# Cross attention with a routed FFN on one core: value blocks packed to 103x32, the attention result turned after the products, and the first layernorm's rows of batches 1 to 3 written by GpSimd

## The chip, the core and the metric

The kernel runs on one core of a Trainium2 chip: TensorE (PE in the rows, its weight loads PEld), VectorE (DVE), ScalarE (ACT), GpSimd (POOL) and SyncE (SP), each with its own instruction stream worked off in order and tied to the others by semaphores. The metric is the device time of one execution in microseconds (us).

## What is computed

```
x = x + xattn(layernorm(x), ctx)      # x: 4 x 512 x 128, ctx: 4 x 77 x 128, 16 heads of 8
x = x + ffn(layernorm(x))             # 8 experts 128->512->128, top 2 of 9 router columns
xattn: q,k,v = y@Wq+bq, ctx@Wk+bk, ctx@Wv+bv; w = softmax(where(mask, -inf, q k^T / sqrt(8)))
       attn = w @ v;  return attn @ Wo + bo
ffn:   probs = softmax(y @ router_w + router_b); gates = the two largest
       out = sum_e gates[e] * gelu(y @ w1[e]) @ w2[e] + gates[8] * y
```

## The kernel before

Everything is float32. The 2048 tokens are 16 tiles of 128 rows, four to a batch. Attention takes one **step** per tile (`step(kind, n, t)`, tile i = 4n + t), written once for each engine; the router of batch n-1 is spread over the steps of batch n. A tile's scores (`scores`, L779) are four matmuls of 32 rows into the four banks of `ps_s`, 308 columns each (4 heads x 77 keys). VectorE takes the row maxima per head (L1071) and subtracts them (L1075) in two halves of 616 columns; ScalarE takes the exponential (`ex`, L658). TensorE turns `ex` in ten 128x128 blocks (L803), ScalarE copies them out of PSUM in three pieces (`exT`, L546), and ten matmuls with `exT` as weights and the value blocks `vbd` of 99 columns as the moving side (L812) give the tokens' unnormalised result together with its denominators. `weigh` (L1092, L1093) divides, `attn_t` turns the result, `project` multiplies by Wo, `residual` (L1083) adds the input, and two statistics operations (L1086, L1087) follow.

The first layernorm's rows of batch n+1 (`xn_sb`, one buffer for four tiles) are made by ScalarE in `store_xn` (L564), in the first step of batch n; TensorE turns them in the second step (`fill_xn`, L738) and makes the batch's queries in the fourth (`fill_q`, L744). The router of batch n-1: `refine2` (VectorE, step 1 of batch n), `norm2` (ScalarE) and `fill_x2n` (TensorE), `logits` (L853), `choose` (L1103 to L1116), `ranks`, and `place` (L1125 to L1137), which gives the slots. GpSimd then scatters the batch's rows to their slots by eight indirect DMAs (`send`, L473) and does four small pieces of the gated sum (`identity`, L484 to L492). After the last batch GpSimd sends the batches 2, 3a and 3b (8, 6 and 2 DMAs) one behind another, the tables of the FFN are read, and the FFN runs over 39 tiles of gathered rows. PSUM tiles `ps_t` are handed between TensorE and ScalarE by numbered fills: a fill waits until the one two numbers earlier has been copied out.

GpSimd's queue around the change, in its own words:

```
            stage_k(1)
            for n in range(1, B - 1):
                stage_k(n + 1)
                prepare(n - 1)
                send(n - 1)
                identity(n - 1)
```

Of the kernel before, what the change touches and what calls it, by code (L numbers as in the profile page):

```python
# [32 lines left out]
def build(nc, x, ctx_in, mask, wq, bq, wk, bk, wv, bv, wo, bo, wr, rb, w1, w2, out, slots, pairs):  # L33
# [12 lines left out]
    NCH = -(-HK // P)  # L46
    HKP = NCH * P
    G = 4
    HG = H // G
    GK = HG * NK  # L50
    FC = F // P
# [12 lines left out]
    PIECES = [(0, 3), (3, 7), (7, NCH)]  # L64
    assert NCH - 7 <= 4
    NH3 = 3
    head0 = [min(P * c // NK, H - NH3) for c in range(NCH)]
    VB = B * NH3 * (DH + 1)
    VC = 11 * (DH + 1)

    es = ExitStack()
    with es:
# [18 lines left out]

        vbd = sb("vbd", [P, B, NCH, VC])
        v_sb = sb("v_sb", [NK, B, H, DH + 1])
        repeat = sb("repeat", [NK, HKP])
        vtail = sb("vtail", [P, 2 * B * NH3 * (DH + 1)])
        headrow3 = sb("headrow3", [P, NCH, NH3, DH + 1])
        headrow = sb("headrow", [P, NCH, H])
# [89 lines left out]
        AV = ps_av[:, 0:H * (DH + 1)].rearrange("p (h d) -> p h d", d=DH + 1)  # L187
# [22 lines left out]
        av_full, av_ready = sem("av_full"), sem("av_ready")  # L210
        at_full, at_used = sem("at_full"), sem("at_used")
# [39 lines left out]
        TAIL_FILL = LAST_FILL + len(ORDER["last"])

        def fill(kind, n, k):

            start = {"first": FIRST_FILL, "mid": MID_FILL, "last": LAST_FILL, "tail": TAIL_FILL}[kind]
            at = ORDER[kind].index(k)
            number = start + at
            if kind == "mid":
                return (n - 1) * EACH + number, number % 2
            return number, number % 2  # L260

# [6 lines left out]
        def stage(r):  # L270

            return "tail" if r >= B - 1 else "last" if r == B - 2 else "mid"

# [4 lines left out]
        def x2n_fills(r):  # L278

            if r == B:  # L280
                return [(FILLS["x2n'"], [TT - 1])]
            _, tiles = part(r)
            return [(FILLS["x2n"] + h, list(tiles)[2 * h:2 * h + 2]) for h in range(2)]

        def router_fill(r, what):

            return fill(stage(r), r + 1, FILLS[what + "'" if r == B else what])

        def slots_of(r):

            _, tiles = part(r)
            return slice(tiles[0], tiles[-1] + 1), TT if r == B else 0

# [87 lines left out]
        def _(pool):  # L381
# [14 lines left out]
            pool.memset(repeat[:, HK:HKP], 0.0).then_inc(consts, 1)  # L396
# [13 lines left out]
            for c in range(NCH):  # L410
                i = pool.tensor_copy(headrow3[:, c, :, :], headrow[:, c, head0[c]:head0[c] + NH3].unsqueeze(2)
                                     .to_broadcast([P, NH3, DH + 1]))
# [862 lines left out]
```

## Time and profile before

| what | value |
|---|---|
| time, median of 3 runs | 235.99 us (234.66 to 236.23) |
| the profiled execution | 236.83 us, its span 235.1 us |
| mean granted TensorE clock | 0.912 |
| busy: PE, DVE, ACT, POOL | 197.0, 151.9, 101.0, 101.4 us |
| set-up and first attention tile | up to about 24 us |
| attention and router steps | about 24 to 116 us |
| GpSimd's last sixteen scatters | 116.27 to 136.53 us |
| FFN over 39 tiles | about 140 to 222 us |
| combining and storing | the last 13 us |

Times inside the trace count from the span's start. The granted clock is the share of full speed that TensorE got; the two levels seen are 1.00 (2.4 GHz) and 0.50 (1.2 GHz).

### The profile page before, as it was taken

Reading aid. Unit: us, or ns where it says so; the run is one execution under the profiler, and the core shown is the slowest. Engines: PE = TensorE matmul, PEld = TensorE weight load, DVE = VectorE, ACT = ScalarE, POOL = GpSimd, SP = SyncE. Lnnn points to the kernel's source line nnn. Section 1 sums busy time; section 2 is a strip of 40 time slices with the busy share of each in tenths; the row PEclk is TensorE's granted clock in tenths of the full one; section 3 lists DMA queues with packets and bytes.
Section 4 is the critical chain, followed back from the end, with each engine's and each line's share of the span. In section 5 each row is a group of like instructions: output and inputs, shape, how many; then the busy total and the mean of one; then the engine's idle time right before and its main releaser. Section 6 shows DMA issues by size and latency. Waiting matters only on the chain.

```text
span 235.1 us, 5330 instructions
## 1 busy us (share of the span) xinstructions
PE 197.0 (84%) x1515; PEld 166.0 (71%) x1518; DVE 151.9 (65%) x496; ACT 101.0 (43%) x209; POOL 101.4 (43%) x147
## 2 busy tenths in 40 slices
PE   7894799999998999999744939999999999999200
PEld 2452488878876887778732319999999999999200
DVE  3699949798889788998856603545555455554135
ACT  2511456677866786578563102333333333333000
POOL 8269101000207840782177782454545444444400
PEclk9999569999999999999985785999999999999855
DMA  3607995000001100110011412122222222220088
GB/s 102 179 0 316 285 336 149 1 3 0 3 1 41 42 0 3 38 39 3 1 53 44 141 42 54 52 72 67 64 66 62 68 62 68 57 58 5 3 273 263
DMA packets 20133, 18.31 MB, mean 78 GB/s; under 512 B 3207, under 2 KB 16576, under 8 KB 20111
## 3 DMA queue, kind: packets, MB, share of 16 engines
q1 hardware_dynamic: 16687, 13.91, 20.3%
q0 software_dynamic: 2272, 3.75, 5.0%
q10 hardware_dynamic: 1152, 0.37, 0.6%
q8 instruction: 11, 0.18, 0.3%
q14 instruction: 11, 0.09, 0.1%
HBM read 10.54 MB, written 8.43 MB: 81 GB/s over the span
## 4 chain that ended last, share of the span: by engine, by line
PE 58%; DVE 21%; ACT 7%; DMA 5%; issue 4%; POOL 2%; SPq 1%; POOLq 0%; DVEq 0%; ACTq 0%
PE ps_s L938 15%; PE ps_av L812 11%; PE ps_av L947 8%; PE ps_o L947 7%; PE ps_t L803 5%; DVE sc L1075 4%; DVE mx L1071 4%; DMA pair_sb<-pairs 3%; ACT ex L658 3%; PE ps_s L779 2%; PE ps_s L715 2%; PE ps_t L929 2%; ACT xn_sb L564 2%; POOL slots L473 2%; PE ps_o L791 1%
## 5 line engine op out<-in xcount | busy, mean ns | idle before, releaser
L520 POOL DMA_INDIRECT pairs<-yg,xg x39 | 38.2, 980 | 40.6 <-DVE yg L1219 39.5
L694 ACT ACTIVATE hT<-ps_s 128x512 f32<-128x512 f32 x39 | 23.3, 597 | 58.7 <-PE ps_s L938 58.7
L473 POOL DMA_INDIRECT slots<-rows,slot x32 | 31.6, 987 | 32.8 <-DVE slot L1137 24.6
L938 PE MATMUL ps_s<-xgT,w_now 128*128 128x128 f32 x312 | 43.2, 283 | 0.0
L812 PE MATMUL ps_av<-vbd,exT 128*128 128x99 f32 x320 | 40.3, 280 | 0.0
L812 PEld LDWEIGHTS ps_av<-vbd,exT 128*128 128x128 f32 x320 | 39.2, 199 | 1.4 <-issue 1.4
L938 PEld LDWEIGHTS ps_s<-xgT,w_now 128*128 128x128 f32 x312 | 39.6, 199 | 0.1
L1212 DVE COPY w_now<-w_sb 128x512 f32 x39 | 17.4, 447 | 19.5 <-issue 15.8
L1071 DVE TENSOR_REDUCE mx<-ps_s 128x8 f32<-128x616 f32 x32 | 25.4, 793 | 2.9 <-PE ps_s L779 2.5
L1075 DVE TENSOR_TENSOR sc<-ps_s,mx 128x616 f32<-128x616 f32 x32 | 25.6, 800 | 1.1
L658 ACT ACTIVATE ex<-sc 128x1232 f32<-128x1232 f32 x16 | 19.7, 1229 | 14.4 <-DVE sc L1075 14.2
L803 PE MATMUL ps_t<-ident,ex 128*128 128x128 f32 x160 | 25.0, 289 | 0.7 <-ACT ex L658 0.5
L546 ACT COPY exT<-ps_t 128x384 f32<-128x384 f32 (+1 forms) x48 | 24.0, 513 | 3.1 <-PE ps_t L803 1.2
L947 PE MATMUL ps_av<-w_sb,hT 128*128 x160 | 21.8, 280 | 0.0
L432 POOL TENSOR_TENSOR kbd<-kT,hm 128x308 f32<-128x308 f32 x4 | 2.8, 701 | 43.7 <-PE ps_s L779 38.0
L803 PEld LDWEIGHTS ps_t<-ident,ex 128*128 128x128 f32 x160 | 18.2, 146 | 3.5 <-ACT ex L658 1.5
L715 PE MATMUL ps_s<-warm 128*128 128x512 bf16 x52 | 16.7, 482 | 4.4 <-DMA slots<-rows,slot 2.6
L947 PE MATMUL ps_o<-w_sb,hT 128*128 x152 | 20.3, 276 | 0.0
L947 PEld LDWEIGHTS ps_av<-w_sb,hT 128*128 128x128 f32 x160 | 19.8, 195 | 0.4 <-issue 0.2
L779 PE MATMUL ps_s<-kbd,qT 32*128 32x308 f32 x128 | 15.7, 490 | 4.8 <-DVE sc L1075 4.5
L947 PEld LDWEIGHTS ps_o<-w_sb,hT 128*128 128x128 f32 x152 | 18.5, 192 | 0.0
L1205 DVE COPY xgT<-ps_t 128x128 f32<-128x128 f32 x39 | 11.1, 283 | 7.3 <-PE ps_t L929 7.3
(162 smaller groups left out, 242.5 us busy)
## 6 DMA issues: line engine op xcount, KB each, us to landing
xg<-slots SPq DMA_DIRECT2D x39, 65.0 KB, 1.8
pairs<-zeros SPq DMA_DIRECT2D x4, 512.0 KB, 4.4
w_sb<-in_L_ffn_w SPq DMA_DIRECT2D x1, 2048.0 KB, 11.2
pair_sb<-pairs SPq DMA_DIRECT2D x3, 512.0 KB, 5.0
x_sb<-in_x SPq DMA_DIRECT2D x4, 256.0 KB, 6.3
out<-out_sb SPq DMA_DIRECT2D x3, 256.0 KB, 3.0
pairs<-yg,xg POOLq DMA_INDIRECT x39, 2.2
slots<-rows,slot POOLq DMA_INDIRECT x32, 2.3
```

The costliest lines, as they stand in the source:

```text
L473: pool.indirect_dma_start(slots, bass.IndirectOffsetOnAxis(ap=slot[k][:, t, c:c + 1], axis=0), rows[:, t, :], None, bounds_check=ROWS - 1, ...
L520: pool.indirect_dma_start(pairs, bass.IndirectOffsetOnAxis(ap=xg[:, u, D + 1:D + 2].bitcast(U32), axis=0), yg[:, u % 4, :], None, bounds_c ...
L546: act.copy(dst, src).then_inc(t_used, 1)
L658: act.activation(ex[:, t % 2, 0:HK], sc[:, t % 2, :], ACT.Exp).then_inc(ex_ready, 1)
L694: act.activation(hT[:, u % 2, :], ps_h[u % 2], ACT.Gelu).then_inc(h_used, 1)
L715: pe.matmul(bank, warm[:, 0:P], warm[:, :], start=True, stop=True)
L803: m = pe.transpose(ps_t[bank][:, P * (c - a):P * (c - a + 1)], ex[:, par, P * c:P * (c + 1)], ident[:, :])
L812: m = pe.matmul(ps_av[:, (DH + 1) * head0[c]:(DH + 1) * head0[c] + VC], exT[:, par, P * c:P * (c + 1)], v, start=c == 0, stop=c == NCH - 1 ...
L938: m = pe.matmul(ps_h[par][:, P * c:P * (c + 1)], w1_now[:, par, P * c:P * (c + 1)], xgT[:, par, :], start=True, stop=True)
L947: m = pe.matmul(ps_y[par], hT[:, par, P * c:P * (c + 1)], w2_sb[:, bass.ds(e + P * c, D)], start=c == 0, stop=c == FC - 1)
L1071: link(dve.tensor_reduce(m, s, AX.X, ALU.max))
L1075: dve.tensor_tensor(o.rearrange("p (g h k) -> p g h k", g=2, k=NK), s, m.rearrange("p (g h) -> p g h", g=2).unsqueeze(3) .to_broadcast([P, ...
```

## The change

It has four parts that hang together.

1. **Value blocks.** The 308 keys of a group of four heads are cut in three pieces of 103 rows (`PC`), so a tile is turned in 12 blocks of 103 columns, and `ex` is copied out in three pieces of 103x512. The weights of the products are now `vst` (103x32 values of one head group) and `sst` (103x32 columns of the key-valid flag, for the denominators), and `exT` (103x128) moves: 24 matmuls a tile, each to 32 partitions of `ps_av`.
2. **Turned raw result.** Since the products come out with the channels on the partitions, ScalarE copies them (`raw_out`, 128x256), TensorE turns both halves (`raw_t`), VectorE divides (`weigh`, one step later than before), and `attn_t`, `project` and `residual` move back by one step as well (`residual(i - 3)`). The last two tiles are divided before they are turned (`weigh_alone`).
3. **Whole-tile maxima.** Maxima and subtraction run over 1232 columns at once; `weigh` and `residual` stand between them, and the next tile's scores wait for the whole subtraction. `place(n)` moves from the last step of batch n+1 to the first step of batch n+2, for batch 2 behind the last tile. The constants of the router and the statistics of batch 3 move from ahead of the first maxima into steps 2 and 3.
4. **Rows on GpSimd.** `store_xn` of batches 1 to 3 goes from ScalarE to GpSimd's queue.

```diff
-    NCH = -(-HK // P)
+    NP = 3
+    PC = -(-GK // NP)
...
             pool.wait_ge(dest_ready, 2 * B)
+            store_xn(1)
             stage_k(1)
             for n in range(1, B - 1):
+                store_xn(n + 1)
                 stage_k(n + 1)
                 prepare(n - 1)
                 send(n - 1)
...
+            def store_xn(n):
+                pool.wait_ge(shift1_ready, 3 if n == B - 1 else 2)
+                pool.wait_ge(t_full, (PRE_XN if n == 1 else fill("xn", n - 1)[0]) + 1)
+                for at in range(n * TT, n * TT + TT):
+                    i = pool.tensor_scalar(xn_sb[:, D * (at % TT):D * (at % TT + 1)], x_sb[:, at * D:(at + 1) * D],
+                                           rstd1[:, at:at + 1], shift1[:, at:at + 1], ALU.mult, ALU.add)
+                i.then_inc(xn_ready, 1)
...
             def step(kind, n, t):            # TensorE
                 i = n * TT + t
                 scores(kind, n, t)
...
+                if i >= 3:
+                    project(i - 3)
+                if t == 3 and kind != "first":
+                    fill_x2n(n - 1)
+                pe.wait_ge(ex_ready, i)
+                transposes(i - 1, 0)
+                transposes(i - 1, 1)
+                if i >= 2:
+                    raw_t(i - 2)
+                transposes(i - 1, 2)
+                if t == 0 and n >= 2:
+                    ranks(n - 2)
+                if t == 1 and kind != "last":
+                    fill_xn(*fill("xn", n + 1), n + 2)
+                if t == 3 and kind != "last":
+                    fill_q(*fill("q", n + 1), fill("xn", n + 1)[0])
...
+                products(i - 1, 0)
+                if i >= 2:
+                    attn_t(i - 2)
+                products(i - 1, 1)
                 if t == 3 and kind != "first":
                     logits(n - 1)
+                products(i - 1, 2).then_inc(av_full, 1)
...
+            def products(i, p):
+                b = i // TT
+                pe.wait_ge(t_used, fill("T", i, p)[0] + 1)
+                for g in range(G):
+                    pe.matmul(ps_av[GD * g:GD * (g + 1), 0:P], vst[0:PC, p, b * G + g, :],
+                              exT[0:PC, i % 2, p, P * g:P * (g + 1)], start=p == 0, stop=p == NP - 1,
+                              skip_group_check=True)
+                for g in range(G):
+                    m = pe.matmul(ps_av[GD * g:GD * (g + 1), P:2 * P], sst[0:PC, p, b, :],
+                                  exT[0:PC, i % 2, p, P * g:P * (g + 1)], start=False, stop=p == NP - 1,
+                                  skip_group_check=True)
...
             def step(kind, n, t):            # VectorE
                 i = n * TT + t
+                maxima(i)
+                if i >= 2:
+                    weigh(i - 2)
...
+                if own:
+                    residual(i - 3)
+                if t == 2 and kind != "first":
+                    refine2(n - 1)
+                less_max(i)
+                if i == NT - 1:
+                    weigh_alone(NT - 2)
+                if own:
+                    stats2(i - 3)
...
+                if t == 0 and n >= 2:
+                    place(n - 2)
+                if t == 1 and kind != "first":
+                    residual(i - 2)
+                    stats2(i - 2).then_inc(stats_ready, 1)
                 if t == 3 and kind != "first":
                     choose(n - 1)
```

**GpSimd's stream** from the second key block (`kbd`) to the third, before; `rows_0` are batch 0's rows, `part` and `base_sb` belong to `identity(0)`:

```order
L432 TENSOR_TENSOR kbd<-kT,hm 128x308 [waits s_full]
L461 COPY rows_0<-rows_0 128x4x128 [waits row_ready]
L473 DMA slots<-rows_0,slot 17536x130 [waits slot_ready,rowb_ready]
L473 DMA slots<-rows_0,slot 17536x130 x7
L484 TENSOR_TENSOR g<-oh,rows_0 128x4 x2
L486 TENSOR_TENSOR g<-g 128x4 [waits g_c]
L488 TENSOR_TENSOR part<-rows_0,g 128x512 [waits g_c]
L492 TENSOR_TENSOR base_sb<-base_sb,part 128x512 [waits g_c]
L432 TENSOR_TENSOR kbd<-kT,hm 128x308 [waits s_full]
```

The same place now:

```order
L502 TENSOR_SCALAR xn_sb<-x_sb,rstd,shift 128x128 [waits t_full,shift1_ready]
L502 TENSOR_SCALAR xn_sb<-x_sb,rstd,shift 128x128 x3
L429 TENSOR_TENSOR kbd<-kT,hm 128x308 [waits s_full]
L458 COPY rows_0<-rows_0 128x4x128 [waits row_ready]
L470 DMA slots<-rows_0,slot 17536x130 [waits slot_ready,rowb_ready]
L470 DMA slots<-rows_0,slot 17536x130 x7
L481 TENSOR_TENSOR g<-oh,rows_0 128x4 x2
L483 TENSOR_TENSOR g<-g 128x4 [waits g_c]
L485 TENSOR_TENSOR part<-rows_0,g 128x512 [waits g_c]
L489 TENSOR_TENSOR base_sb<-base_sb,part 128x512 [waits g_c]
L502 TENSOR_SCALAR xn_sb<-x_sb,rstd,shift 128x128 [waits t_full,shift1_ready]
L502 TENSOR_SCALAR xn_sb<-x_sb,rstd,shift 128x128 x3
```

The upper four `xn_sb` writes are batch 2's, the lower four batch 3's; these stand behind the scatter of batch 0 and its `identity`.

**TensorE's stream** in step 9, the second of batch 2, before: from the last turned blocks to the turning of batch 3's rows.

```order
L791 MATMUL ps_o<-wo_sb,avT 128x128 [waits at_used]
L803 MATMUL ps_t<-ident,ex 128x128 [waits t_used]
L803 MATMUL ps_t<-ident,ex 128x128 x2
L812 MATMUL ps_av<-vbd,exT 128x99 [waits t_used,av_ready]
L812 MATMUL ps_av<-vbd,exT 128x99 x2
L812 MATMUL ps_av<-vbd,exT 128x99 [waits t_used]
L812 MATMUL ps_av<-vbd,exT 128x99 x3
L812 MATMUL ps_av<-vbd,exT 128x99 [waits t_used]
L812 MATMUL ps_av<-vbd,exT 128x99 x2
L738 MATMUL ps_t<-ident,xn_sb 128x128 [waits xn_ready,t_used]
L738 MATMUL ps_t<-ident,xn_sb 128x128 x3
```

The same place now:

```order
L793 MATMUL ps_o<-ident,raw 128x128 [waits raw_ready]
L793 MATMUL ps_o<-ident,raw 128x128
L815 MATMUL ps_t<-ident,ex 103x128 [waits t_used]
L815 MATMUL ps_t<-ident,ex 103x128 x3
L746 MATMUL ps_t<-ident,xn_sb 128x128 [waits xn_ready,t_used]
L746 MATMUL ps_t<-ident,xn_sb 128x128 x3
L822 MATMUL ps_av<-exT,vst 32x128 [waits t_used,raw_ready]
L822 MATMUL ps_av<-exT,vst 32x128 x3
L826 MATMUL ps_av<-exT,sst 32x128 x4
```

The turning of batch 3's rows moved from behind the tile's products to ahead of them.

**VectorE's stream** in step 5, an ordinary step and the pull of one more residual, before:

```order
L1071 TENSOR_REDUCE mx<-ps_s 128x8 [waits s_full]
L1075 TENSOR_TENSOR sc<-ps_s,mx 128x616 [waits ex_ready,dve_c]
L1071 TENSOR_REDUCE mx<-ps_s 128x8 [waits s_full]
L1075 TENSOR_TENSOR sc<-ps_s,mx 128x616 [waits dve_c]
L1083 TENSOR_TENSOR base_sb<-ps_o,xb_sb 128x128 [waits o_full]
L1086 BN_STATS st<-base_sb 128x6 [waits x2_ready]
L1087 BN_AGGR mv<-st 128x2 [waits dve_c]
L1092 RECIPROCAL rsum<-ps_av 128x16 [waits av_full]
L1093 TENSOR_TENSOR av<-ps_av,rsum 128x128 [waits dve_c]
```

Now:

```order
L1083 TENSOR_REDUCE mx<-ps_s 128x16 [waits s_full]
L1110 RECIPROCAL inv<-ps_o 128x16 [waits raw_full,dve_c]
L1111 TENSOR_TENSOR av<-ps_o,inv 128x128 [waits dve_c]
L1097 TENSOR_TENSOR base_sb<-ps_o,xb_sb 128x128 [waits o_full]
L1090 TENSOR_TENSOR sc<-ps_s,mx 128x1232 [waits ex_ready]
L1104 BN_STATS st<-base_sb 128x6 [waits x2_ready]
L1105 BN_AGGR mv<-st 128x2 [waits dve_c]
L1097 TENSOR_TENSOR base_sb<-ps_o,xb_sb 128x128 [waits o_full]
L1104 BN_STATS st<-base_sb 128x6 [waits x2_ready]
L1105 BN_AGGR mv<-st 128x2 [waits dve_c]
```

Division and residual moved in between the maxima and the subtraction, and the second residual of this step belongs to a projection that TensorE makes only behind the next tile's scores.

## Rows read from the trace of the kernel before

**Rows 1.** Stretches: length, busy time of each engine (instructions), granted clock, DMA share, GB/s.

```profile
25.00:30.00 5.00, 4.72 (x17) 2.60 (x18) 4.79 (x12) 3.53 (x7) 0.00 (x0) 0.50 0.99 310
60.00:70.00 10.00, 9.94 (x86) 8.00 (x86) 8.53 (x38) 7.41 (x16) 1.26 (x2) 1.00 0.00 0
```

**Rows 2.** Timeline, end of attention: start, length, instruction, [idle before <- what ended it].

```profile
115.18 0.23 DVE L1137 TENSOR_REDUCE slot<-prod 128x8 uint32<-128x72 f32 x1
116.27 1.03 POOL L473 DMA_INDIRECT slots<-rows,slot  x1 [8.84 <-DVE slot L1137]
...
124.98 0.21 DVE L1137 TENSOR_REDUCE slot<-prod 128x6 uint32<-128x54 f32 x1
...
135.56 0.97 POOL L473 DMA_INDIRECT slots<-rows,slot  x1 [0.30 <-issue]
```

**Rows 3.** Timeline of the start.

```profile
16.60 0.38 DVE L985 BATCH_NORM_AGGREGATE mv<-st 128x2 f32<-128x6 f32 x4
...
18.19 4.94 POOL L449 TENSOR_TENSOR xb_sb<-x_sb,bo_sb 128x512 f32<-128x512 f32 x4
...
23.08 1.03 POOL L456 COPY rows<-dest 128x4 int32<-128x4 int32 x8
23.20 0.80 DVE L1071 TENSOR_REDUCE mx<-ps_s 128x8 f32<-128x616 f32 x1
```

**Rows 4.** Timeline of one step (the last of batch 1), with the router's work.

```profile
59.36 0.28 DVE L1083 TENSOR_TENSOR base_sb<-ps_o,xb_sb 128x128 f32<-128x128 f32 x1
...
60.10 0.23 DVE L1092 RECIPROCAL rsum<-ps_av 128x16 f32<-128x16 f32 x1
...
60.36 0.29 DVE L1093 TENSOR_TENSOR av<-ps_av,rsum 128x128 f32<-128x128 f32 x1
...
60.45 0.80 PE L779 MATMUL ps_s<-kbd,qT 32*128 32x308 f32 x8
...
61.18 1.10 PE L853 MATMUL ps_t<-wr_sb,x2nT 128*128 128x64 f32 x8
61.28 0.80 DVE L1071 TENSOR_REDUCE mx<-ps_s 128x8 f32<-128x616 f32 x1 [0.63 <-PE ps_s L779]
...
62.12 0.80 DVE L1075 TENSOR_TENSOR sc<-ps_s,mx 128x616 f32<-128x616 f32 x1
...
64.33 1.05 PE L744 MATMUL ps_t<-xnT,wq_sb 128*128 128x512 f32 x2
64.37 0.19 DVE L1103 TENSOR_TENSOR lgx<-lg_sb,rb_sb 128x36 f32<-128x36 f32 x1
...
66.07 0.20 DVE L1116 TENSOR_TENSOR lgx<-lgx,top 128x44 f32<-128x44 f32 x1
...
67.88 0.18 DVE L1125 TENSOR_REDUCE lsum<-lex 128x4 f32<-128x36 f32 x1
...
69.03 0.23 DVE L1137 TENSOR_REDUCE slot<-prod 128x8 uint32<-128x72 f32 x1
```

**Rows 5.** Groups by form: tiles, shapes, count | busy us, mean ns | idle before.

```profile
L812 PE MATMUL ps_av<-vbd,exT 128*128 128x99 f32 x320 | 40.3, 280 | 0.0
...
L803 PE MATMUL ps_t<-ident,ex 128*128 128x128 f32 x160 | 25.0, 289 | 0.7 <-ACT ex L658 0.5
...
L658 ACT ACTIVATE ex<-sc 128x1232 f32<-128x1232 f32 x16 | 19.7, 1229 | 14.4 <-DVE sc L1075 14.2
...
L546 ACT COPY exT<-ps_t 128x512 f32<-128x512 f32 x16 | 9.4, 585 | 0.0
...
L461 POOL COPY rows<-rows 128x512 f32<-128x512 f32 x3 | 1.8, 613 | 0.0
...
L1034 DVE TENSOR_REDUCE kmean<-kT 128x4 f32<-128x308 f32 x1 | 0.5, 474 | 0.0
```

**Rows 6.** Timeline, GpSimd's scatter of batch 0 and the end of its `identity`.

```profile
70.27 1.16 POOL L473 DMA_INDIRECT slots<-rows,slot  x1 [7.63 <-DVE slot L1137]
...
82.28 1.27 POOL L492 TENSOR_TENSOR base_sb<-base_sb,part 128x512 f32<-128x512 f32 x1
```

More of the change, by code:

```diff
@@ L50, in build @@
     GK = HG * NK
+    NP = 3
+    PC = -(-GK // NP)
+    HKP = HK + 4
     FC = F // P
@@ L63, in build @@
     assert D == P and S % P == 0 and H * DH == D
[L64 to L69, printed above, removed]
+    GD = HG * DH
+    assert GD == 32 and PC <= P and NP * PC - GK < HKP - HK
+    assert all(PC * p // NK >= p and (PC * (p + 1) - 1) // NK <= p + 1 or p == NP - 1 for p in range(NP))
     es = ExitStack()
@@ L278, in x2n_fills @@
         def x2n_fills(r):
[L280 to L287, printed above, removed]
+            tiles = list(part(r)[1])
+            return [(h, tiles[2 * h:2 * h + 2]) for h in range(-(-len(tiles) // 2))]
         def slots_of(r):
@@ L783, in attn_t, with raw_t @@
-            def attn_t(i, par, first):
+                if i > 0:
+                    pe.wait_ge(s_used, i)
+                for g in range(G):
+                    r = slice(32 * g, 32 * g + 32)
+                    m = pe.matmul(ps_s[:, g, 0:GK], qT[r, P * t:P * (t + 1)],
+                                  kbd[r, :, :].rearrange("p h k -> p (h k)"), start=True, stop=True)
+                m.then_inc(s_full, 1)
+            def raw_t(i):
+                pe.wait_ge(raw_ready, i + 1)
+                if i % TT == 0 and i > 0:
+                    pe.wait_ge(x2_ready, i)
+                for h in range(2):
+                    m = pe.transpose(ps_o[:, P * (h + 1):P * (h + 2)], raw[:, i % 2, P * h:P * (h + 1)], ident[:, :])
+                m.then_inc(raw_full, 1)
@@ L899, in _ @@
             batches(pe, step)
-            attn_t(NT - 2, 0, False)
-            attend("tail", B, 0, NT - 1, B - 1, 1)
-            attn_t(NT - 1, 1, False)
+            project(NT - 3)
+            pe.wait_ge(ex_ready, NT)
+            for p in range(NP):
+                transposes(NT - 1, p)
+            pe.wait_ge(av_ready, NT - 1)
+            for p in range(NP - 1):
+                products(NT - 1, p)
+            products(NT - 1, NP - 1).then_inc(av_full, 1)
+            ranks(B - 2)
+            project(NT - 2)
+            project(NT - 1)
             fill_x2n(B - 1)
-            project(NT - 1, 1)
             for r in (B - 1, B):
@@ L1169, in step @@
[L1169 to L1175 removed]
+            batches(dve, step)
+            residual(NT - 3)
+            stats2(NT - 3)
+            place(B - 2)
+            residual(NT - 2)
+            stats2(NT - 2).then_inc(stats_ready, 1)
             refine2(B - 1)
[L1177 removed]
```

439 lines of the change are left out of this document (200 added, 239 removed).

## Prediction

> **What bounds the kernel now.** I read the stretches first. In attention TensorE is almost never free: 9.94 of 10 us at full clock between 60 and 70 us, with VectorE at 8.53 close behind [rows 1]. So a lighter TensorE need not make the step shorter; VectorE and the waits between the two have to follow. Second, the end of attention: batch 2's slots are there at 115.18 + 0.23 = 115.41, the first of GpSimd's last sixteen scatters starts 0.86 later, they run one behind another, 1.29 apart, to 136.53, and then the FFN begins [rows 2]. Batch 3's slots, at 125.19, are early enough for the ninth (126.6). The rest is untouched by the change, so **the change is worth what it does to the moment of batch 2's slots, 115.41**. I follow the new order to that moment. Third, the start: VectorE has batch 2's statistics at 16.98 but begins the first maxima at 23.20 [rows 3].
>
> **Prices.** A whole-tile maximum: 308 columns take 0.474 [rows 5], 616 take 0.80 [rows 4], so 1232 about 0.80 + 2 x 0.33 = 1.45; the subtraction the same. Two halves of both took 61.28 to 64.37, 3.09 [rows 4], so 0.2 a tile is saved. Division 0.55 (60.10 to 60.65), residual 0.31, its two statistics 0.43 (59.67 to 60.10), `choose` 1.90 (64.37 to 66.27), `place` 1.38 (67.88 to 69.26), all [rows 4]; `refine2`, five chained small operations, 0.95 at `place`'s pace. Scores to the next maximum 0.83 (60.45 to 61.28), logits 1.1, queries 1.05 [rows 4]; the exponential 1.23, a copy of 512 columns 0.585 [rows 5]. A transpose 25.0/160 = 0.16 at most, at best 0.11; 12 cost 1.3 to 1.9, with their copies in between.
>
> The 24 products have no row. Each is two passes, as the 160 now are 320 records. If the four 32-column groups run side by side it is 12 turns of 40.3/320 = 0.126, 1.5 us; one behind another it is 48 x 0.126 = 6.0. The nearest row is the scores, also four quarters of the array: eight passes of 308 columns took 0.80, less than the 1.10 of eight passes of only 64 columns over the whole array [rows 4]. So quarters overlap, and I take 1.5 (now: 20 x 0.126 = 2.5).
>
> **The start.** Without the constants and batch 3's statistics VectorE begins at about 16.9 instead of 23.20. Maxima and subtraction 2.9, `refine1` 0.95, four value-block operations about 2.5: 23.2. But TensorE must turn batch 1's rows before tile 0's products, and GpSimd makes them behind the four `xb` (4.94) and the destinations (1.03) [rows 3]. These begin about 1 us earlier, since the cleared value block is half as wide: 23.1. Four operations of 128x128 have no row: no less than one 128x512 copy, 0.61 [rows 5], no more than one two-input pass, 1.24 [rows 3], plus four launches, 1.8; I take 1.4. So 24.5; turning 0.45, products 1.5, scores 0.83: tile 2's maxima at 27.4. Tile 3's follow 4.7 later (1.45 + 0.55 + 1.45 + batch 3's statistics 1.2): 32.1. Step 3 (1.45 + 0.55 + 0.31 + 1.45 + 0.43, constants 8 x 0.15 = 1.2) ends at 37.5 and waits for batch 3's seeds, which ScalarE makes behind the queries and the exponential, to 38.9, refine 0.85: tile 4's at 39.7. (Beside GpSimd's `xb` the constants and batch 3's statistics filled 16.98 to 23.20 [rows 3], so the constants may cost up to 5, 2.3 more than the seeds hide; GpSimd is idle there now, so I take 1.2.) TensorE is half idle until 25, and the clock stood at 0.50 in this stretch before too [rows 1]: at that level turning, products and scores cost another 2.8; I take half, 1.5: **41.2**.
>
> **Steps 4 to 8**, from maxima to maxima. A plain step closes a ring, as the next scores wait for the whole subtraction: 1.45 + 0.55 + 0.31 + 1.45 + 0.1 + 0.83 = **4.7** (statistics hide under the scores). TensorE ends about 0.45 before the ring, so its own saving buys nothing. Step 5 adds the pulled residual: the projection behind the next scores 0.4, residual and statistics 0.74, and 0.5 for the rows that TensorE turns: 6.4. Step 6 has `refine2` for the residual: 5.35. Step 7 goes by the logits: after maxima at 0.85 from its scores, x2n transposes, their copies and the raw copy hold tile copies back to 3.7; queries 0.9, two product groups and a transpose 1.15, logits 1.1, copy, all ahead of `choose`: 7.2, with `choose` 9.1, less 0.85: 8.25. Sum 24.7: tile 8's maxima at 65.9. Step 8 reaches `place(0)` after 1.45 + 0.55 + 0.31 + 1.45 + 0.43 and ends it at 71.5. (Before: 69.26.) The early start is nearly spent by then.
>
> **The wait that decides.** GpSimd's stream is in order. Batch 3's rows stand behind batch 0's scatter and `identity`, which need batch 0's slots. Before, the DMAs began 1.01 after the slots and `identity` ended 13.28 later (70.27 to 83.55) [rows 6]. So rows come at 71.5 + 1.0 + 13.3 + 1.4 = 87.2. TensorE comes to `fill_xn` in step 9 three us after scores at 69.7: 72.7. It waits **14.5 us**; behind the wait are tile 8's products, `attn_t` of tile 7 and tile 10's scores, and VectorE and ScalarE run dry behind those. Nothing covers it: rows before came from ScalarE, which waited for no slot.
>
> After 14.5 idle us the clock is at 0.50 (before, it stood there behind the late first maxima, [rows 1]). Turning, products, scores and projection to tile 10's maxima take 3.9 at full and about 7 at half; I take 7.0: 94.2. Then steps 10 to 14 by the same prices, with `place(1)` in step 12 and no rows to turn: 5.35 + 8.25 + 5.6 + 5.8 + 5.3 = 30.3. Step 15 and what stands ahead of `place(2)`: 4.45 to the subtraction's end (0.7 of it waiting for the raw turn), 2.05 for tile 14's products and its division, 0.43, `choose` 1.90, tile 13's residual 0.8, `place` 1.5: 11.2. **Slots of batch 2 at 135.7 against 115.41: +20.3.** GpSimd is free by then (batch 1's slots at about 113.3, + 1.0 + 13.3 + 0.6 = 128.2). Batch 3's slots, by their former distance from the second layernorm, follow 9.8 later, inside the eight scatters' 10.3.
>
> **Sum.** Span 235.1 + 20.3 = 255.4, the profiled execution 236.83 + 20.3; that one lies 0.8 above the median, so 235.99 + 20.3 = **256 us**.
>
> **Rivals.**
> - *Products one behind another.* TensorE then has 0.8 + 0.3 + 1.6 + 0.25 + 6.0 = 9 us a step with its share of the rest instead of 6.3: +2.7 x 15 = 40, 296 us. Against it: the overlapping scores. 6%.
> - *TensorE becomes the ring after all.* It changes six times a step between whole array and quarters instead of twice. If each change empties the array, it costs up to a matmul's length less its turn, 0.28 - 0.126 = 0.15 [rows 5]; 0.6 a step, against 0.45 of slack, or the thinner stream keeps falling to half clock: +5 to +10, 261 to 266. 13%. The Trainium skill (TensorEngine Tiling (Array Packing), Key Properties) says that a change of tiling mode, not of tile, drains TensorE, which speaks for this rival; no row here prices it.
> - *The wait isn't there* (rows come in time, as the change would have it): 256 - 14.5 - 3.1 = 238.5, 1.1% above before, since the later `place` and the longer steps 7 and 15 stay. For it speaks only that GpSimd was idle 7.63 us ahead of its scatter [rows 6], against it that the rows stand behind the scatter in the stream. 3%, about within 1%.
> - *Faster.* VectorE's ring lets go, and each step costs only VectorE's own work: 4 x 4.2 + 1.9 + 1.4 + 0.95 = 21 a batch, 5.2 a step instead of 6.3, and the wait is hidden too: 16.9 + 16 x 5.2 = 100, 221 us. With the wait in place, 5.2 a step gives 238, so faster begins where the wait shrinks below some 13 us at that pace, or at 5.8 a step without it. In-order rows speak against both. 3%.
>
> **How the numbers follow.** The forecast holds 75%, with 249 to 263 as its own range: down 3 for full clock after the wait, 1.5 for the start, 0.8 for the rows, 2 for prices taken high; up 1.5 for the start, 2.3 for the constants, 0.4 for the rows and 0.2 a step. The range for eight in ten takes in the second rival: 247 to 268. A change of 1%, 2.4 us, is about what a measurement of this kernel can tell from none. Slower: forecast, first two rivals, 94%; within 1%: 3%; faster: 3%.
>
> **What would show it.** GpSimd's eight scatters of batch 0 directly ahead of batch 3's `xn_sb`, and a wait of 12 to 16 us of TensorE on that at about 73 to 87 us, with granted clock 0.50 at its end; first maxima at 17; about 4.7 from maxima to maxima in plain steps, with VectorE waiting for scores; products at 1.5 a tile; slots of batch 2 at about 136. Products of 5 us a tile, or maxima that wait on TensorE in plain steps, would show the rivals; no wait at the rows of batch 3 would undo the forecast.

## The result: 9.4% slower, most of it by one wait

The changed kernel takes 258.19 us (257.03 to 258.69, four runs) against 236.11 us for the kernel before beside it: a ratio of 1.094 (95% interval 1.088 to 1.100). The profiled execution took 257.03 us with a span of 255.1 (before 235.1) and a mean granted clock of 0.904 (before 0.912); it is the shortest of the four, whose other spans are 256.3 to 256.9 at clocks of 0.887 to 0.893.

| moment | before | forecast | after |
|---|---|---|---|
| first maxima | 23.20 | 16.9 | 16.10 |
| maxima of tile 4 | 45.57 | 41.2 | 40.57 |
| maxima of tile 8 | 69.18 | 65.9 | 65.53 |
| slots of batch 0 | 69.26 | 71.5 | 70.82 |
| rows of batch 3 | | 87.2 | 86.84 |
| TensorE's wait for them | none | 14.5 | 14.50 |
| maxima of tile 10 | 79.94 | 94.2 | 94.22 |
| slots of batch 2 | 115.41 | 135.7 | 135.81 |

The wait, in the timeline of the kernel after around 71 to 95 us (start, duration, engine, line, operation; in brackets the idle time ahead of it and what ended it):

```profile
70.59 0.23 DVE L1161 TENSOR_REDUCE slot<-prod 128x8 uint32<-128x72 f32 x1
70.73 1.43 DVE L1083 TENSOR_REDUCE mx<-ps_s 128x16 f32<-128x1232 f32 x1
71.83 1.20 POOL L470 DMA_INDIRECT slots<-rows,slot  x1 [13.59 <-issue]
...
83.86 1.26 POOL L489 TENSOR_TENSOR base_sb<-base_sb,part 128x512 f32<-128x512 f32 x1
85.11 1.73 POOL L502 TENSOR_SCALAR xn_sb<-x_sb,rstd,shift 128x128 f32<-128x128 f32 x4
86.99 1.09 PE L746 MATMUL ps_t<-ident,xn_sb 128*128 128x128 f32 x4 [14.50 <-POOL xn_sb L502]
...
93.47 0.29 DVE L1097 TENSOR_TENSOR base_sb<-ps_o,xb_sb 128x128 f32<-128x128 f32 x1 [18.72 <-PE ps_o L807]
94.22 1.41 DVE L1083 TENSOR_REDUCE mx<-ps_s 128x16 f32<-128x1232 f32 x1
```

Read it from the bottom. VectorE's residual comes after 18.72 idle us, for TensorE's projection, and TensorE had stood still for 14.50 us, for rows that GpSimd wrote from 85.11 on. GpSimd was at work meanwhile (10.72 of the 12.8 us below), with the eight scatters of batch 0 and the small pieces of its sum, and those could not begin before VectorE's slots at 70.82. Before, the same scatter and pieces ran at nearly the same time [rows 6]; behind them stood batch 3's key blocks, which TensorE needs only for tile 12 (first maxima at 92.78). The same stretch by windows (busy time of each engine and the granted clock):

```profile
core 0: us, PE busy (x) PEld busy (x) DVE busy (x) ACT busy (x) POOL busy (x), PEclk, DMA share, GB/s
74.00:86.80 12.80, 0.00 (x0) 0.00 (x0) 0.71 (x3) 0.00 (x0) 10.72 (x16) 0.60 0.10 32
88.00:94.20 6.20, 6.20 (x68) 4.27 (x68) 0.67 (x3) 2.25 (x4) 0.00 (x0) 0.55 0.01 3
94.20:108.00 13.80, 12.09 (x159) 8.29 (x159) 9.72 (x35) 10.03 (x22) 1.26 (x2) 1.00 0.01 2
```

TensorE did nothing in 12.8 us; behind that it worked 6.2 us mostly at the level of 0.50 (1.2 GHz; the mean is 0.55), then again at 1.00. Before, TensorE worked 9.94 of 10 us in the stretch from 60 to 70 us [rows 1].

The start, which answers [rows 3], and the end of attention, which answers [rows 2]:

```profile
16.10 1.41 DVE L1083 TENSOR_REDUCE mx<-ps_s 128x16 f32<-128x1232 f32 x1
16.25 4.94 POOL L446 TENSOR_TENSOR xb_sb<-x_sb,bo_sb 128x512 f32<-128x512 f32 x4
18.90 1.10 DVE L1005 TENSOR_SCALAR veps<-mv 128x8 f32<-128x8 f32 x1
20.04 1.19 DVE L1007 TENSOR_TENSOR nt<-seed 128x8 f32<-128x8 f32 x1
22.31 1.74 POOL L502 TENSOR_SCALAR xn_sb<-x_sb,rstd,shift 128x128 f32<-128x128 f32 x4
24.19 0.63 PE L746 MATMUL ps_t<-ident,xn_sb 128*128 128x128 f32 x4 [1.71 <-POOL xn_sb L502]
```

```profile
136.67 1.04 POOL L470 DMA_INDIRECT slots<-rows,slot  x1 [8.82 <-DVE slot L1161]
...
146.48 0.21 DVE L1161 TENSOR_REDUCE slot<-prod 128x6 uint32<-128x54 f32 x1
147.55 0.97 POOL L470 DMA_INDIRECT slots<-rows,slot  x1 [0.91 <-ACT rows L584]
```

The first of the last sixteen scatters starts 20.40 later than before, and the span is 20.0 longer. The ninth starts 0.86 behind batch 3's slots, which is the usual way from slots to scatter, so it is the slots that end the 0.91 and not the `rows` named there.

The groups that answer [rows 5] (busy us, mean ns, idle time ahead and its main releaser):

```profile
L1083 DVE TENSOR_REDUCE mx<-ps_s 128x16 f32<-128x1232 f32 x16 | 22.9, 1430 | 5.6 <-PE ps_s L783 5.5
L822 PE MATMUL ps_av<-exT,vst 103*32 103x128 f32 x384 | 21.3, 295 | 0.0
L826 PE MATMUL ps_av<-exT,sst 103*32 103x128 f32 x384 | 20.6, 288 | 0.0
```

The records of a product last 0.29 us each but start about 0.03 apart, so their sums say nothing of the cost.

### The profile page after: what moved, and what is told of

The parts are those of the page before. It is cut to its first block, busy times and chain, and to the rows that moved or that the text cites. A ratio compares the mean times of both kernels' runs of the same rounds, so it can differ in the third digit from the quotient of the medians.

```text
span 255.1 us, 6322 instructions
## 1 busy us (share of the span) xinstructions
PE 197.6 (77%) x2013; PEld 154.3 (60%) x2016; DVE 146.8 (58%) x469; ACT 102.4 (40%) x210; POOL 102.9 (40%) x150
## 4 chain that ended last, share of the span: by engine, by line
PE 54%; DVE 21%; POOL 8%; issue 7%; DMA 5%; ACT 3%; SPq 1%; POOLq 0%; DVEq 0%
PE ps_s L953 14%; PE ps_av L962 7%; PE ps_o L962 6%; PE ps_t L815 5%; POOL slots L470 4%; PE ps_av L822 4%; DVE mx L1083 4%; PE ps_s L783 3%; PE ps_av L826 3%; DMA pair_sb<-pairs 2%; DVE sc L1090 2%; PE ps_t L846 2%; PE ps_o L807 2%; PE ps_t L944 2%; PE ps_s L723 2%
## 5 line engine op out<-in xcount | busy, mean ns | idle before, releaser
L953 PEld LDWEIGHTS ps_s<-xgT,w_now 128*128 128x128 f32 x312 | 37.9, 192 | 0.7 <-DVE xgT L1248 0.6
L815 PE MATMUL ps_t<-ident,ex 128*103 128x128 f32 x192 | 28.7, 286 | 4.5 <-ACT exT L554 2.7
L554 ACT COPY exT<-ps_t 103x512 f32<-103x512 f32 x48 | 26.5, 586 | 11.9 <-PE ps_t L815 11.8
L815 PEld LDWEIGHTS ps_t<-ident,ex 128*103 128x103 f32 x192 | 22.6, 171 | 11.1 <-ACT exT L554 6.6
L1255 DVE COPY w_now<-w_sb 128x512 f32 x39 | 17.6, 450 | 18.9 <-issue 16.4
L1083 DVE TENSOR_REDUCE mx<-ps_s 128x16 f32<-128x1232 f32 x16 | 22.9, 1430 | 5.6 <-PE ps_s L783 5.5
L1090 DVE TENSOR_TENSOR sc<-ps_s,mx 128x1232 f32<-128x1232 f32 x16 | 22.9, 1433 | 0.1
L822 PE MATMUL ps_av<-exT,vst 103*32 103x128 f32 x384 | 21.3, 295 | 0.0
L826 PE MATMUL ps_av<-exT,sst 103*32 103x128 f32 x384 | 20.6, 288 | 0.0
L1097 DVE TENSOR_TENSOR base_sb<-ps_o,xb_sb 128x128 f32<-128x128 f32 x16 | 4.5, 284 | 22.0 <-PE ps_o L807 22.0
L783 PE MATMUL ps_s<-kbd,qT 32*128 32x308 f32 x128 | 14.0, 510 | 2.0 <-DVE sc L1090 1.8
```

Source lines behind the costliest of these rows:

```text
L554: act.copy(dst, src).then_inc(t_used, 1)
L783: m = pe.matmul(ps_s[:, g, 0:GK], qT[r, P * t:P * (t + 1)], kbd[r, :, :].rearrange("p h k -> p (h k)"), start=True, stop=True)
L815: m = pe.transpose(ps_t[bank][0:PC, P * g:P * (g + 1)], ex[:, i % 2, at:at + PC], ident[:, :])
L822: pe.matmul(ps_av[GD * g:GD * (g + 1), 0:P], vst[0:PC, p, b * G + g, :], exT[0:PC, i % 2, p, P * g:P * (g + 1)], start=p == 0, stop=p == N ...
L826: m = pe.matmul(ps_av[GD * g:GD * (g + 1), P:2 * P], sst[0:PC, p, b, :], exT[0:PC, i % 2, p, P * g:P * (g + 1)], start=False, stop=p == NP ...
L953: m = pe.matmul(ps_h[par][:, P * c:P * (c + 1)], w1_now[:, par, P * c:P * (c + 1)], xgT[:, par, :], start=True, stop=True)
```

## The experiments

The theory was that GpSimd's queue order costs the time. Against it stood TensorE as the bound (a drain at each change between whole array and quarters, or products that do not overlap), and, once the order was mended, the question of what else the change costs and gives. "Base" below is `rows_early`.

**1. The wait alone taken away.** In GpSimd's queue:

```
+ store_xn(2); stage_k(2); store_xn(3); prepare(0); send(0); identity(0); ...
- store_xn(2); stage_k(2); prepare(0); send(0); identity(0); store_xn(3); ...
```

> The changed kernel with one move in GpSimd's queue: the rows of batch 3 are written right behind the key blocks of batch 2, ahead of batch 0's scatter instead of behind it. Theory (the wait on batch 3's rows): TensorE's 14.5 us wait at 72.5 to 87.0 goes, and the half-clock resume with it, so tile 10's maxima follow tile 9's by about the 6.7 us that tile 6's follow tile 5's instead of 23.5: 16.8 us less, about 241 us, a ratio of 1.02 to the kernel before. What is left above the kernel before must then sit in the steps (25.0 us a batch against 23.6) and behind the last tile. Rival (lighter but more often switched TensorE is the bound, and the wait only hides it): TensorE has work to catch up, steps 9 to 15 grow, and the time stays above 250.

240.07 us, a ratio of 1.018 (1.011 to 1.024); 18.1 us less than the change. The timeline of `rows_early`, VectorE's maxima of tiles 9 and 10:

```profile
70.90 1.43 DVE L1086 TENSOR_REDUCE mx<-ps_s 128x16 f32<-128x1232 f32 x1
76.89 1.41 DVE L1086 TENSOR_REDUCE mx<-ps_s 128x16 f32<-128x1232 f32 x1
```

Tile 10 follows tile 9 by 5.99 instead of 23.49; from tile 3 on the other steps are those of the change within 0.02 us. The theory held, and no work of TensorE came out from under the wait.

**2. The wait alone put in.** The kernel before, with `store_xn` of batches 1 to 3 moved to GpSimd's queue as in the change (`store_xn(n + 1)` ahead of `stage_k(n + 1)` in its loop) and taken from ScalarE.

> The kernel before with the fourth part of the change alone: batches 1 to 3 get their first-layernorm rows from GpSimd, batch 3's behind batch 0's scatter and its four small operations. Theory (the queue order alone makes the wait): batch 0's slots stand at 69.4, the scatter and the small operations end at 83.6, the rows at 85.3; TensorE comes to them at about 78.2, so it waits about 7 us, and with 2 to 3 us at half clock behind that the time is 244 to 246 us, a ratio of 1.035 to 1.045. Rival (the wait needs the other parts, since here TensorE turns the rows at the end of its step, behind the products): 236 us, no change.

244.88 us, ratio 1.041 (1.034 to 1.048). The timeline of `before_rows_pool`:

```profile
67.52 0.23 DVE L1145 TENSOR_REDUCE slot<-prod 128x8 uint32<-128x72 f32 x1
71.95 0.79 DVE L1079 TENSOR_REDUCE mx<-ps_s 128x8 f32<-128x616 f32 x1
...
82.04 1.73 POOL L507 TENSOR_SCALAR xn_sb<-x_sb,rstd,shift 128x128 f32<-128x128 f32 x4
83.92 1.09 PE L746 MATMUL ps_t<-ident,xn_sb 128*128 128x128 f32 x4 [7.85 <-POOL xn_sb L507]
86.38 0.80 DVE L1079 TENSOR_REDUCE mx<-ps_s 128x8 f32<-128x616 f32 x1 [8.83 <-PE ps_s L787]
```

So the fourth part of the change makes a wait by itself, as the theory had it. The rows are finished 16.02 us behind batch 0's slots in both kernels, but TensorE comes to them 8.32 behind the slots here (76.07) and 1.67 behind them in the change (72.49), so the wait is 6.65 shorter. Of that, 2.36 come from TensorE's order: it turns the rows behind the products, 4.12 behind tile 9's first maxima instead of 1.76. The larger share, 4.29, comes from the third part of the change: with `place` still at the end of batch 1's last step the slots stand 4.20 ahead of those maxima (67.75 and 71.95), in the change 0.09 behind them (70.82 and 70.73).

**3. Half tiles again.** Two halves of maxima and subtraction in `rows_early`, division and residual behind both:

```
- maxima(i); weigh(i - 2); residual(i - 3); less_max(i)
+ maxima(i, 0); less_max(i, 0); maxima(i, 1); less_max(i, 1); weigh(i - 2); residual(i - 3)
```

> The kernel rows_early with the maxima and the subtraction in two halves again, each half of the scores released by its own subtraction, division and residual behind both. Theory (the ring scores, maxima, subtraction sets the plain step): VectorE's waits for the scores of 0.5 to 0.9 us a step go, two more operations cost 0.2, so 0.3 to 0.7 in some 11 steps, 3 to 7 us less than rows_early. Rival (TensorE's own work sets the step as soon as the ring lets go): within 1.5 us of rows_early.

257.67 us, ratio 1.091 (1.082 to 1.099): 17.6 more than base, against both. The table of waits of `rows_early_halves` (us in total, times, the longest; base has 2.7 in total there) and TensorE between 58 and 62 us:

```profile
PEld ps_o L805 <- DVE av L1117: 16.0, 11, 3.0
```

```profile
58.92 0.40 PE L830 MATMUL ps_av<-exT,sst 103*32 103x128 f32 x8
60.57 0.33 PE L805 MATMUL ps_o<-ident,av 128*128 128x128 f32 x1 [1.25 <-DVE av L1117]
```

`attn_t` stands between a tile's first and second product group in TensorE's queue and needs the division. Behind both halves the division comes 3.1 us after the maxima begin instead of 1.5, so the products behind `attn_t` wait, and the next scores behind them. The place of `weigh` between maxima and subtraction, which the forecast took for a detail of the change, is what keeps this queue moving.

**4. `attn_t` and the logits out of the products.** The rival with the drain asks for this one:

```
- products(0); attn_t(i - 2); products(1); logits(n - 1); products(2)
+ products(0); products(1); products(2); attn_t(i - 2); logits(n - 1)
```

> The kernel rows_early with the 24 products of a tile in one piece: the turn of the divided result and the logits move behind them, so TensorE changes between whole array and quarters twice a step less, and four times less in the fourth steps. Theory (the ring scores, maxima, subtraction sets the plain step, and a change of the array's use costs no time that shows): plain steps stay 4.5 and 5.2 us, the time 239 to 241; the fourth step may lose up to 0.5 because the logits come behind all products. Rival (each change empties the array, 0.15 us each): 0.3 to 0.6 us a step less, 233 to 236.

244.31 us, ratio 1.033 (1.027 to 1.039), 4.2 more than base, against both. The edit takes out fewer changes than its forecast counts. In base an ordinary step goes from scores to whole-array work, products, `attn_t`, products and the next scores; now the scores follow `attn_t`. That is one change less (products straight to scores, which use the array in different pieces, 103x32 and 32x128), in the fourth steps three less. The first steps stayed at 4.53 and 5.20; the second ones, in which TensorE has hardly a gap (below), fell by 0.15 and 0.11. In both traces the way from the last group of products to `attn_t` takes 0.33 to 0.34 us from start to start (70.15 to 70.48 below, 61.34 to 61.68 in base), against 0.22 to 0.24 from group to group. So a change there costs some 0.11, near the 0.15 at most that the rival took; the rival's 0.3 to 0.6 a step is not there, as so many changes were not taken out.

The third steps took 5.21 and 5.29 (5.16 and 5.17 in base), the fourth ones 9.51 and 9.42 instead of 8.59, more than the 0.5 allowed for, and batch 0's last step 8.84 instead of 7.38. By the timeline of `rows_early_products_last` the fourth steps pay in ScalarE's queue, and a step earlier:

```profile
56.69 0.27 ACT L625 COPY avT<-ps_o 128x128 f32<-128x128 f32 x1 [1.12 <-PE ps_o L804]
56.85 1.65 ACT L596 ACTIVATE rows<-base_sb,shift,rstd 128x128 f32<-128x128 f32 x4
58.41 1.22 ACT L668 ACTIVATE ex<-sc 128x1232 f32<-128x1232 f32 x1
59.52 0.62 ACT L557 COPY x2nT<-ps_t 128x256 f32<-128x256 f32 x2
60.02 1.09 PE L818 MATMUL ps_t<-ident,ex 128*103 128x128 f32 x8 [0.81 <-ACT x2nT L557]
```

In the third step the copy of `attn_t` is now waited for 1.12 us (0.25 in base), and the router's rows stand behind it. So their turned copies `x2nT` come behind the exponential, and TensorE turns `ex` 1.94 us behind the fourth step's maxima (58.08) instead of 1.12. That is 0.82 of the 0.92 lost; the logits behind all products add 0.21 and the rest gives 0.10 back. With the products in one piece a tile's 24 can be read off: six groups of eight records from 69.03 on, 0.22 to 0.24 apart, some 1.34 us a tile:

```profile
69.03 0.43 PE L825 MATMUL ps_av<-exT,vst 103*32 103x128 f32 x8
69.27 0.40 PE L829 MATMUL ps_av<-exT,sst 103*32 103x128 f32 x8
...
70.15 0.40 PE L829 MATMUL ps_av<-exT,sst 103*32 103x128 f32 x8
70.48 0.33 PE L804 MATMUL ps_o<-ident,av 128*128 128x128 f32 x1
```

**5. Both together**, with the halves woven (`maxima 0, less_max 0, maxima 1, weigh, residual, less_max 1`) on the kernel of experiment 4.

> The kernel rows_early_products_last with the maxima and the subtraction in two halves and the division and the residual ahead of the second subtraction. Theory (in rows_early_halves TensorE stood still between the products because the turn of the divided result waited there for a division that came behind both halves; what the halves give to the ring is real): no such wait is left in the products, VectorE's waits for scores fall to under 0.4 us a step, and the time is 2 to 5 us under rows_early, 235 to 238. Rival (halves lose by themselves, TensorE being the bound): over 245.

248.23 us, ratio 1.050 (1.044 to 1.056), 3.9 more than that kernel and again against the theory. The third steps did shrink, from 5.2 to 4.55, so the ring is real there; the fourth steps grew to 10.2 and 11.5, the second of these partly at half clock (0.85). Why the fourth steps pay so much was not followed further.

**6. Quarters of the array.** The matmuls of a piece in another order: values and flags of one quarter behind each other, instead of four values and then four flags.

> The kernel rows_early with the products of a piece in another order: both matmuls of a quarter of the array (values, then flags) behind each other, then the next quarter, instead of four values and then four flags. Theory (24 products take 1.5 us a tile because neighbours in different quarters run side by side): two neighbours in one quarter can't, so a piece's eight matmuls take up to twice 0.5 us, 2.2 to 3 us a tile, and the time grows by 5 to 15 us over rows_early's 240. Rival (the instruction stream, some 32 ns a pass, sets the pace of the products, not the quarters): 1.5 us a tile and 240 us as before.

240.92 us in its single execution, base within its spread, with the same 0.22 to 0.24 from group to group. So the forecast's price of the products was nearly right (1.34 measured, 1.5 forecast), but this experiment's theory, that neighbours must lie in different quarters, is not borne out. That the products run denser than whole-array matmuls is (a record starts every 0.03 us; before, 20 took 57.58 to 59.86, one every 0.11); which of them run side by side is open.

**7. The router a step later.** In base, `logits` and `choose` of batches 0 and 1 move from the fourth step to the next batch's first, `ranks` and `place` to its second.

> The kernel rows_early with the router of batches 0 and 1 one step later: logits and choose in the first step of batch n+1 and ranks and place in its second, so that nothing waits for the logits in the fourth step. Theory (choose waits for logits that stand between the products, and the next maxima wait behind choose): the fourth steps shrink from 8.6 to about 5.5, the first grow from 5.2 to 6.5, the second hide place in a wait that is there, together 1.4 us a batch, 2.8 us less than rows_early. Rival (logits and queries fill TensorE, so the time of the fourth step only moves to the first): within 1 us of rows_early.

245.63 us, ratio 1.040 (1.033 to 1.047), 5.6 more than base, against both. GpSimd and TensorE in `rows_early_tail_later`:

```profile
89.86 0.71 POOL L431 TENSOR_TENSOR kbd<-kT,hm 128x308 f32<-128x308 f32 x1
90.66 1.41 PE L790 MATMUL ps_s<-kbd,qT 32*128 32x308 f32 x8 [2.90 <-issue]
92.13 1.44 DVE L1092 TENSOR_REDUCE mx<-ps_s 128x16 f32<-128x1232 f32 x1 [5.19 <-PE ps_s L790]
```

The slots came 4.6 us later, and the scatter with them (its last DMA starts at 85.79). Behind it in the same queue stand batch 3's key blocks, for which tile 12's scores now wait: the same fault again with another victim. To test that, two buffers of key blocks, staged ahead of the scatter:

> The kernel rows_early_tail_later with two buffers of key blocks, so that GpSimd stages the blocks of batch 3 ahead of batch 0's scatter. Theory (rows_early_tail_later lost its gain to a second wait behind the same scatter: tile 12's scores wait until 90.66 for key blocks that stand behind batch 0's scatter in GpSimd's queue): tile 12's maxima come at about 88.5 instead of 92.13 and no half-clock stretch follows, so 4.5 to 6 us less than rows_early_tail_later and 0 to 1 less than rows_early: 239 to 241. Rival (logits ahead of the transposes in the first steps are the cause): still 243 or more.

240.92 us, ratio 1.019 (1.013 to 1.025): tile 12's maxima at 88.59, and 4.7 us back. But no gain over base remains: in the steps of tiles 7, 8, 9 and 10 the distances are 6.71, 6.74, 6.34 and 5.21, in sum 25.0, where base has 8.59, 5.20, 5.99 and 5.17, in sum 24.95. The time of the fourth step only moved, as the rival of experiment 7 had it.

**8. Behind the last tile.** Batch 2's slots come 7.5 us behind the last tile's first maxima before (107.92 to 115.41) and 11.8 in base (106.67 to 118.47). The edit changes base's order in the tail in three queues:

```
+ TensorE:  logits(2) ahead of tile 14's products; ranks(2) ahead of tile 15's transposes;
+           project(14) ahead of tile 15's products
+ VectorE:  less_max(15); choose(2); weigh_alone(14); residual(13); ...; place(2); ...
+ ScalarE:  router_exp(2), ranks_out(2) ahead of ex_t(15); logits_out(3) ahead of norm2_again(3)
```

> The kernel rows_early with another order behind the last tile's maxima: the logits of batch 2 ahead of tile 14's products, choose right behind the last subtraction, the ranks ahead of tile 15's transposes and place right behind tile 14's division; tile 14's projection ahead of tile 15's products; the second copy of batch 3's rows behind its logits. Theory (behind the last tile the changed kernel loses 4.3 us because place of batch 2 and tile 14's projection stand behind tile 15's products): batch 2's slots, 11.8 us behind the last maxima in rows_early, come 9.5 behind them, batch 3's first slots 1.5 to 2 us earlier too, the ninth of the last scatters starts at 128.0 to 128.7 instead of 130.19, and the time is 238.2. Rival (batch 3's chain sets the end and only gets operations put ahead of it): 240, no change, with the ninth scatter still at 130.

238.13 us, ratio 1.008 (1.004 to 1.012), 1.9 less than base. The timeline of `rows_early_tail`, batch 3's slots and the ninth scatter:

```profile
126.99 0.21 DVE L1166 TENSOR_REDUCE slot<-prod 128x6 uint32<-128x54 f32 x1
128.06 0.97 POOL L470 DMA_INDIRECT slots<-rows,slot  x1 [0.46 <-ACT rows L587]
```

Batch 2's slots stand at 116.79 instead of 118.47, 10.3 behind the last tile's maxima where 9.5 was forecast, and the ninth scatter starts at 128.06 instead of 130.19.

**9. The start.** Two moves on top of that: GpSimd's four additions `xb` behind batch 1's rows, and the refinement of batch 3's statistics a step later.

> The kernel rows_early_tail with two more moves: GpSimd's four additions of the bias (xb) go behind batch 1's rows, and the refinement of batch 3's statistics goes from the fourth step into the fifth. Theory (the start is bound by the refinement that runs beside GpSimd's additions, and tile 4's maxima wait for batch 3's seeds although its scores are there): the refinement's first two operations take 0.17 each instead of 1.1 and 1.2, tile 0's products start 1.5 to 2 us earlier, tile 4's maxima follow tile 3's by 5.7 instead of 7.4, and the time is 235 to 236, level with the kernel before. Rival (both moves only shift waits, TensorE at half clock bounds the start): 238.

234.65 us, ratio 0.993 (0.989 to 0.997): the change with four orders mended is a little faster than the kernel before. VectorE at the start of `rows_early_tail_start`:

```profile
19.24 0.16 DVE L1011 TENSOR_SCALAR veps<-mv 128x8 f32<-128x8 f32 x1
19.43 0.17 DVE L1013 TENSOR_TENSOR nt<-seed 128x8 f32<-128x8 f32 x1
```

The two operations that took 1.10 and 1.19 beside `xb` take 0.16 and 0.17. Tile 1's maxima come 5.27 behind tile 0's instead of 7.33, and tile 4's follow tile 3's by 5.80 instead of 7.38.

**10. The early start in the kernel before.** Its constants of the router go from ahead of the first maxima into the fourth step; nothing else of the change.

> The kernel before with the router's constants behind the first tiles (in the fourth step) instead of ahead of the first maxima; nothing else of the change. Theory (the early start is worth something by itself and was covered in the changed kernel by its longer steps): the first maxima begin at 18.2 instead of 23.2; the refinement then runs beside GpSimd's four additions and loses some 2 us of the 5 (its first two operations took 1.1 and 1.2 there in the changed kernel instead of 0.17), so tile 1's maxima come at 25.7 instead of 28.5, and 2 to 3 us are left at batch 2's slots: 233 to 234 us. Rival (an early start is eaten by the chain of value blocks, products and half clock whatever the steps are): 235.5 to 237.

232.54 us, ratio 0.989 (0.981 to 0.996). First maxima at 18.34, tile 1's at 25.42, tile 8's at 66.61 against 69.18, batch 2's slots at 112.83 against 115.41: of the 3.1 us that tile 1 gains, 2.6 arrive, and none is given back behind tile 8.

**11. With the additions later** (one wait of GpSimd for the refinement, ahead of `xb`):

> The kernel before_early_start with one wait more: GpSimd begins its four additions of the bias (xb) only behind the refinement of the statistics. Theory (the additions slow the refinement's small operations beside them): its five operations take 0.9 us instead of 2.8, the value blocks and batch 1's rows come 1.9 us earlier, tile 1's maxima at 23.5 instead of 25.4, and the time is 230.5 to 231. Rival (TensorE at half clock bounds the start of this kernel): 232.5, as before_early_start.

229.64 us, ratio 0.971 (0.964 to 0.979), the fastest kernel here. Its four times lie between 227.9 and 231.9, and the profiled execution is the longest of them, so only the start is read from it: the five operations in 0.98 us, tile 1's maxima at 24.00 (25.42 without the wait).

```profile
21.44 0.16 DVE L991 TENSOR_SCALAR veps<-mv 128x12 f32<-128x12 f32 x1
...
24.00 0.79 DVE L1074 TENSOR_REDUCE mx<-ps_s 128x8 f32<-128x616 f32 x1
```

## Why the prediction was right

**The moment it rested on** was the right one: batch 2's slots moved by 20.40 and the first of the last sixteen scatters with them; the span by 20.0. The median moved by 22.1, some 2 more than the profiled spans, since the profiled execution is the shortest of the changed kernel and was above the median before; this is not part of the mechanism.

**The wait that decides** was in the right place and of the right size (14.50), because each of its parts was a row of before: 1.0 to the first scatter, 13.3 for eight scatters and the small pieces, and 1.7 instead of the 1.4 taken for four `store_xn` (0.435 each). That it came out to the hundredth is luck: the slots came 0.7 earlier than forecast, the rows took 0.3 more, and TensorE came 0.2 earlier. Experiments 1 and 2 show it from both sides. Taking it away gave 18.1 us where wait and half clock were put at 14.5 + 3.1.

**The start** came to 40.57 against 41.2, in part by luck. `refine1` took 2.9 instead of 0.95 beside `xb`, but the first maxima came 0.8 earlier and the value blocks took 1.66 instead of 2.5 (21.80 to 23.46), so the products still waited for the rows, as forecast. The constants took 0.85 instead of 1.2, because casts that took 1.2 each beside GpSimd before took 0.16 with GpSimd idle. The first of them, in the kernel before and in the changed one:

```profile
18.27 1.22 DVE L1052 CAST iota<-iota9i 128x9 f32<-128x9 int32 x1
37.20 0.15 DVE L1068 CAST iota<-iota9i 128x9 f32<-128x9 int32 x1
```

**Steps 4 to 8** sum to 24.96 against 24.7, and 10 to 14 to 29.79 (94.22 to 124.01) against 30.3. The forecast gave one reason for all plain steps, the ring of scores, maxima and subtraction with TensorE 0.45 ahead of it. That is so in step 4 and in the third steps only. In base, by windows, step 4 and then from tile 8's maxima to tile 12's:

```profile
40.75:45.27 4.52, 3.33 (x62) 2.20 (x63) 3.91 (x9) 2.12 (x4) 0.00 (x0) 1.00 0.98 354
65.70:70.90 5.20, 4.89 (x78) 3.44 (x77) 4.96 (x17) 3.64 (x8) 0.00 (x0) 1.00 0.00 0
70.90:76.89 5.99, 5.97 (x86) 4.62 (x85) 4.59 (x11) 3.80 (x7) 3.98 (x4) 1.00 0.10 32
76.89:82.06 5.17, 3.76 (x66) 2.38 (x65) 4.04 (x11) 4.48 (x11) 3.95 (x5) 1.00 0.15 49
82.06:90.65 8.59, 8.23 (x94) 5.83 (x95) 5.64 (x24) 5.54 (x12) 4.21 (x8) 1.00 0.02 7
```

TensorE has 1.19 free in step 4, and 0.31, 0.02, 1.41 and 0.36 in the four others: where the ring sets the step it is far more than 0.45 ahead, and in the second and fourth steps it is itself nearly full. Over batches 1 and 2 it is busy 44.79 of 49.90 us in base and 45.51 of 47.21 before, only 0.36 a batch less. The products are some 0.9 a tile shorter (2.28 before, 1.34 now); two more transposes of `ex` and two of the raw result, at up to 0.16 each, take back some 0.6 by estimate, and the ways out of the products 0.2. So a lighter TensorE, on which the first paragraph of the prediction put its doubt, hardly came about. A batch is 1.35 us longer because of idle time, 2.6 instead of 0.85 a batch, most of it in step 4 and the third steps.

**Behind the last tile** the forecast had 11.2 from step 15's maxima to the slots and 11.8 was measured; it had batch 3's slots 9.8 later, in time for the ninth scatter, and they came 10.9 later, late for it by 0.61. Experiment 8 shows that the order there, not the work, costs about 2 of the 4.3 lost.

**The rivals.** *Products one behind another* (296) falls with 1.34 us a tile. *TensorE becomes the ring by draining* falls on its size. It took six changes a step instead of two; by TensorE's stream an ordinary step has five and a fourth one seven. The way out of the products costs some 0.11 more than from group to group (experiment 4), twice in an ordinary step, and steps 4 to 8 came to 24.96 against 24.7 with no sign of the 5 to 10 us. The Trainium skill (TensorEngine Tiling (Array Packing), Key Properties) says that a change of tiling mode drains TensorE; the traces agree with a cost of that kind, 0.11 us from products to `attn_t`, and don't show what it consists of. *Faster* (221) asked for a ring that lets go and a hidden wait; with the wait taken away the kernel is still 1.8% above the one before. *The wait isn't there* was priced at 238.5 and measured, in experiment 1, at 240.07.

## What to carry to other kernels

Before moving an operation to a less busy engine, write down what stands ahead of it in that engine's queue and what that waits for: 1.7 us of work on an idle GpSimd cost 18 us because a scatter, waiting for slots, stood ahead of it, and when only the scatter came later, the key blocks behind it became the next victim. Queue what is ready early ahead of what waits, and keep short chained operations of VectorE away from GpSimd's large passes. With four orders mended the change stands at 0.993 of the kernel before, and that kernel with two orders of its start mended, and none of the new blocks, products and maxima, at 0.971: no run here shows a gain by the changed work itself.

## What the runs showed of the hardware

VectorE's small operations between SBUF tiles stall beside GpSimd's 128x512 additions: 1.10 and 1.19 us against 0.16 and 0.17 when GpSimd is idle, about the length of one addition (4.94/4 = 1.24), while maxima of 1.41 that read PSUM ran beside them undisturbed. The Trainium skill (SBUF — State Buffer, "SBUF: two separate sides") has VectorE and GpSimd share a pair of ports as an exclusive lock that is held for a whole instruction; the traces agree with a stall of about one such instruction, here and at the casts of 1.2 us (three of the four before; the fourth, started right behind a stalled one, took 0.15).

The reciprocal of 128x128 elements took 0.95 us, against 0.29 for a product of the same size; it stands twice in the tail (`weigh_alone`).
